# A decoder layer on eight cores: projection weight loads issued from ScalarE, a second bank pair for projection tile 1, and a new order of steps

## The chip, the cores and the metric

The kernel runs as one program on the 8 cores of one Trainium2 chip, cores 0 to 3 on one die and 4 to 7 on the other. Each core works on its own with five engines that run separate instruction streams and meet at semaphores: TensorE (PE, matmuls into PSUM), VectorE (DVE), ScalarE (ACT), GpSimd (POOL) and SyncE (SP, which here only issues DMAs). The metric is the device time of one execution, in microseconds (us), on the slowest core.

## The reference, cut to what matters

```python
def reference(x, fside, ctx, Wq, bq, Wk, bk, Wv, bv, Wo, bo, rand_matrix, lut, gate_idx, up_idx, down_idx):
    x = x + attn(layernorm(x))                      # 4 x 512 x 512 float32
    x = x + expert(layernorm(x), fside, ctx)        # two int8-quantised linears with a SiLU gate
    x = x + ffn(layernorm(x))                       # weights are lut[idx], 16 values, 1376 hidden
    return x
# attn: q, k, v = h @ W.T + b (16 query heads, 8 key/value heads of 32); q and k are rotated by position,
#       normalised to length 1, multiplied by rand_matrix; features sin(p), cos(p);
#       for each position the heads are mixed with each other: out = qp @ (kp^T @ v); then out @ Wo.T + bo
# expert: smooth-quant linear: per-column factor, per-row int8 steps, integer product, twice
# ffn: silu(h @ lut[gate_idx].T) * (h @ lut[up_idx].T) @ lut[down_idx].T
```

## The kernel before

**Work and tiles.** Each core has one of the 4 sequences and computes the 512 rows of the attention and of the quantised layer's column statistics, in 4 tiles of 128 rows; the last layer (the feed-forward part, FFN) is done for the core's own 256 rows. Products that need float32 precision are made of three float16 products (high x high, high x low, low x high), in `product`, line 985.

**Projection.** The weights of q, k and v come as four blocks of 128 x 1024 float32 (512 KB each, step `w_load`, line 439, on SP's DMA queue). ScalarE scales and rounds each block to float16 (`weights`, line 610), and VectorE computes what is left over (`weights`, line 761). A tile of x is normalised (statistics on VectorE, line 753; rsqrt on GpSimd, line 496; shift on VectorE, line 717; the row itself on ScalarE, line 564), transposed on TensorE (`xT`, line 1038) and split in a high and a low part (lines 617 and 781). Then four `qkv` steps per tile, one for each block of weights, add 6 matmuls each to a pair of PSUM banks, banks 0 and 1 of the tile `fb`, and the last one adds the bias (line 1061). ScalarE reads that pair three times: squares (line 623), q and k (line 630), v (line 636). Since all four tiles use the same pair, a tile's first product waits until the three reads of the tile before it are done (lines 1043 to 1046).

**Attention after the projection.** VectorE sums the squares (line 786), GpSimd raises them to the power -1/2 (line 524), VectorE and GpSimd make the two parts of the rotation (lines 796 and 533) and GpSimd adds them (line 514); VectorE scales and transposes (`rot`, lines 802 and 807). TensorE multiplies by the random matrix (`proj`, line 1072), into banks 2 and 3 of `fb`, the pair of the turned rows; ScalarE and VectorE reduce the result (lines 642 and 811) and take the sine (line 646). Then `score` (line 1083), the mask (line 820), `mix` (line 1094), a split (lines 650 and 824), and for all tiles together the output product `wo` (line 1106).

**Decoding the FFN weights.** All along, the 33 chunks of FFN weights are decoded from 4-bit indices: SP loads int32 indices (line 409), ScalarE makes bytes of them (`compact`, line 583) and its own queue stores them to a scratch in DRAM (`spill`, line 588); SP reads them back four times replicated (line 417) for a pair of chunks; VectorE makes 4 feature tiles per pair (`features`, line 749); TensorE runs 4 `decode` steps of 8 matmuls per chunk (line 994), ScalarE reads the result (`high`, line 601), TensorE subtracts it (`remainder`, line 1028), ScalarE reads the rest (`low`). There are 132 decode steps in all. The FFN then needs the decoded weights in their order.

**What sets the order.** Nothing is scheduled at run time. Five strings, one per engine (`MERGE`), list the steps one letter each, and every engine runs its string in order, waiting at each step for its semaphores. In them `x` is a decode step, `F` a remainder, `D` a feature tile, `I` a projection step, `Q` the product with the random matrix, `Z` the output product, `~`, `d`, `e` and `'` the FFN, `A` an index load, `B` compact, `C` on ScalarE the spill and on SP the replicated read, `b` a load of projection weights. A DMA is issued by the sequencer of the engine whose string names it, so it too stands behind the waits of the steps ahead of it. The letter 'setup' at the head of ScalarE's program (line 575) waits until GpSimd has finished its seven clears.

## Time and profile before

| | us |
|---|---|
| median of 3 runs (209.03 to 212.37) | 209.95 |
| the profiled execution | 209.62 |
| span of its slowest core, first to last instruction | 207.8 |
| spans of the eight cores | 202.6 to 207.8 |
| TensorE busy on the slowest core | 178.9 (86%) |
| VectorE busy | 147.4 (71%) |
| ScalarE busy | 103.0 (50%) |
| GpSimd busy | 61.0 (29%) |
| chain that ended last: share of TensorE, VectorE, DMA, ScalarE | 45%, 28%, 11%, 7% |

A busy share is a mean over stages of different kinds. The page of the profile also shows the span in 40 slices, the DMA queues, the chain of waits that ended last, and the costliest groups of instructions; the trace behind it can be asked for any stretch. In a row of the timeline the text in brackets at the end is how long the engine sat idle before the row, and which instruction's end released it. "SPq" and "ACTq" are DMAs issued by SP and by ScalarE.

### The profile page before, as it was taken

To read this page: it belongs to the slowest core of one execution; us is meant where nothing else is said; L and a number is where in the kernel's file an instruction comes from. 1 tells how busy PE (TensorE), PEld (TensorE's weight loads), DVE (VectorE), ACT (ScalarE), POOL (GpSimd) and SP (SyncE) were. 2 spreads that over 40 slices of the span, in tenths; PEclk is the share of its full clock that TensorE was granted. 3 is DMA by queue.
4 is the path that set the end of the run, shared out by engine and by line. 5 is a ranking of instruction groups with operands and counts; after the bars stand their busy time and mean duration, and the time that the engine had idled before them with its cause. 6 is when DMAs were issued, how large, how long until landed. Compare 5 with 4: busy or idle time off the path is not lost.

```text
span 207.8 us, 5466 instructions; the slowest of 8 cores (202.6 to 207.8 us)
## 1 busy us (share of the span) xinstructions
PE 178.9 (86%) x2278; PEld 97.0 (47%) x2280; DVE 147.4 (71%) x281; ACT 103.0 (50%) x176; POOL 61.0 (29%) x55
## 2 busy tenths in 40 slices
PE   0049697999998969989868999999999999999994
PEld 0034253445555534434423434444378776477741
DVE  2178379999999959989999789999926361703202
ACT  2193556654975622285758767686635121223200
POOL 4200499999970000220470001500202110402110
PEclk9999999999999999999995799999999999999999
DMA  5894189978676665998594321700520410000002
GB/s 158 246 310 141 22 178 295 285 230 262 150 210 166 140 234 192 279 290 302 102 282 174 113 92 58 271 6 0 188 95 28 125 40 3 3 0 0 3 0 101
DMA packets 20531, 30.00 MB, mean 144 GB/s; under 512 B 6615, under 2 KB 10840, under 8 KB 20506
## 3 DMA queue, kind: packets, MB, share of 16 engines
q1 hardware_dynamic: 18058, 27.52, 44.2%
q10 hardware_dynamic: 2448, 2.13, 3.1%
q8 instruction: 18, 0.29, 0.6%
q14 instruction: 7, 0.06, 0.1%
HBM read 26.46 MB, written 3.18 MB: 143 GB/s over the span
## 4 chain that ended last, share of the span: by engine, by line
PE 45%; DVE 28%; DMA 11%; ACT 7%; issue 5%; SPq 2%; DVEq 0%; ACTq 0%
PE fb L985 17%; PE cb L994 13%; DVE features L749 9%; PE qb L985 7%; DMA region<-wqkv 4%; DMA idx_raw<-indices 4%; DMA idx_rep<-idx_scr 4%; DVE small L910 2%; PE fb L994 2%; DVE home L937 1%; DVE region L811 1%; PE qb L1094 1%; PE qb L1083 1%; PE cb L1028 1%; ACT home L663 1%
## 5 line engine op out<-in xcount | busy, mean ns | idle before, releaser
L994 PE MATMUL cb<-features,table 128*32 128x512 fp8e5 (+1 forms) x864 | 55.2, 386 | 3.2 <-issue 1.6
L749 DVE TENSOR_SCALAR features<-idx_rep,flip_sb 128x2048 uint16<-128x2048 uint16 (+2 forms) x68 | 49.6, 763 | 4.9 <-PE cb L994 4.7
L994 PEld LDWEIGHTS cb<-features,table 128*32 128x32 f16 x864 | 21.5, 97 | 27.4 <-issue 8.6
L985 PE MATMUL fb<-wqkv_h,xnT 128*128 128x512 f16 x64 | 20.9, 394 | 3.6 <-ACT home L623 1.9
L583 ACT ACTIVATE idx_code<-idx_raw 128x1024 uint8<-128x1024 int32 (+2 forms) x17 | 17.2, 1019 | 8.2 <-DMA idx_raw<-indices 8.2
L964 DVE TENSOR_TENSOR sil<-sil,fb 128x256 f32<-128x256 f32 (+1 forms) x11 | 4.6, 420 | 22.5 <-PE fb L985 21.9
L551 POOL TENSOR_TENSOR home<-sil,home 128x256 f16<-128x256 f32 (+1 forms) x11 | 7.5, 686 | 43.2 <-ACT home L570 43.2
L524 POOL TENSOR_TENSOR rn<-rn,mhalf 128x24 f32<-128x24 f32 x4 | 17.6, 4394 | 0.1
L496 POOL TENSOR_TENSOR rstdq<-rstdq,mhalf 128x1 f32<-128x1 f32 x6 | 4.1, 690 | 39.7 <-DVE rstdq L712 39.7
L985 PE MATMUL qb<-down,home 128*128 128x512 f16 (+1 forms) x66 | 15.6, 379 | 0.0
L985 PE MATMUL fb<-xnT,gate_h 128*128 128x256 f16 (+1 forms) x88 | 15.0, 273 | 0.0
L985 PE MATMUL fb<-xnT,up_h 128*128 128x256 f16 (+1 forms) x88 | 15.0, 273 | 0.0
L1038 PE MATMUL qb<-id,xa 128*128 128x128 f32 x16 | 3.4, 352 | 12.9 <-ACT xa L564 12.9
L985 PE MATMUL fb<-wqkv_l,xnT 128*128 128x512 f16 x32 | 12.6, 395 | 0.0
L985 PEld LDWEIGHTS fb<-wqkv_h,xnT 128*128 128x128 f16 x64 | 6.4, 101 | 12.7 <-issue 3.9
L697 ACT ACTIVATE sil<-fb 128x256 f32<-128x256 f32 (+1 forms) x11 | 4.2, 382 | 16.3 <-PE fb L985 15.7
L994 PE MATMUL fb<-features,table 128*32 128x512 fp8e5 x192 | 12.1, 380 | 0.0
L985 PE MATMUL fb<-xnT,up_l 128*128 128x256 f16 (+1 forms) x44 | 12.0, 273 | 0.0
L985 PE MATMUL fb<-xnT,gate_l 128*128 128x256 f16 (+1 forms) x44 | 12.0, 273 | 0.0
L538 POOL TENSOR_TENSOR small<-small,phalf 128x4 f32<-128x4 f32 x2 | 3.5, 1752 | 28.0 <-DVE small L880 28.0
L533 POOL TENSOR_TENSOR region<-region,sin_sb 128x384 f32<-128x384 f32 x8 | 10.5, 1333 | 2.6 <-ACT region L630 2.4
L570 ACT ACTIVATE home<-sil 128x256 f16<-128x256 f32 (+1 forms) x11 | 4.4, 413 | 12.0 <-DVE sil L964 12.0
(157 smaller groups left out, 343.7 us busy)
## 6 DMA issues: line engine op xcount, KB each, us to landing
idx_raw<-indices SPq DMA_DIRECT2D x31, 256.0 KB, 5.5
idx_rep<-idx_scr SPq DMA_DIRECT2D x15, 512.0 KB, 5.3
region<-wqkv SPq DMA_DIRECT2D x4, 512.0 KB, 9.0
idx_scr<-idx_code ACTq DMA_DIRECT2D x15, 128.0 KB, 3.2
xa<-xperm SPq DMA_DIRECT2D x4, 256.0 KB, 6.6
home<-wo SPq DMA_DIRECT2D x4, 256.0 KB, 5.4
xa<-xnat SPq DMA_DIRECT2D x4, 256.0 KB, 4.4
home<-sideT SPq DMA_DIRECT2D x4, 256.0 KB, 5.9
```

Of the source, the lines that this page charges most:

```text
L496: nc.gpsimd.tensor_tensor(rstd2[a][:, t:t + 1], rstd2[a][:, t:t + 1], mhalf[:, 0:1], ALU.pow).then_inc(rstd_ready[a], 1)
L524: nc.gpsimd.tensor_tensor(rn[:, m % 2], rn[:, m % 2], mhalf[:], ALU.pow).then_inc(rn_ready, 1)
L533: last = nc.gpsimd.tensor_tensor(half(qsin, a), half(q, 1 - a), half_row(sin_sb, m, a), ALU.mult)
L551: nc.gpsimd.tensor_tensor(hT[0:M, 1, m, :], sil[0:M, m % 2, :], hT[0:M, 0, m, :], ALU.subtract).then_inc(h_lo, 1)
L570: nc.scalar.activation(hT[0:M, 0, u, :], sil[0:M, u % 2, :], ACT.Copy).then_inc(h_hi, 1)
L583: nc.scalar.activation(idx_code[:, b % CODES, 0:columns], idx_raw[:, b % RAW, 0:columns], ACT.Copy, scale=float(1 << CODE_SHIFT)).then_inc ...
L697: nc.scalar.activation(sil[0:M, m % 2, :], ffn_bank(2 * m)[0:M, 0:OWN], ACT.Silu, scale=1.0 / WSCALE).then_inc(silu_ready, 1)
L749: V.tensor_scalar(features[:, g % RING, 0:words], idx_rep[:, b % REPS, 0:words], flip_sb[:, m:m + 1], None, ALU.bitwise_xor).then_inc(feat ...
L910: V.tensor_reduce(small[:, 16 + 4 * i + t:17 + 4 * i + t], quant[b].operands[r][i][:, t, :], AX.X, ALU.max, apply_absolute_value=True).the ...
L964: V.tensor_tensor(sil[0:M, m % 2, :], sil[0:M, m % 2, :], ffn_bank(2 * m + 1)[0:M, 0:OWN], ALU.mult).then_inc(h_ready, 1)
L985: last = T.matmul(dst, a, b, start=start and n == 1, stop=stop and n == total)
L994: last = T.matmul(decoded(k)[R * q:R * q + R, 0:columns], table[:, part, m, :], slot[:, pair * q + columns * i:pair * q + columns * i + co ...
```

## The change

Four things change. The four loads of projection weights are issued by ScalarE's queue instead of SP's. Tile 1 of the projection goes to banks 2 and 3 of `fb`, so that the products of tiles 0 and 1 can be open at the same time; tile 2 waits for the reads of tile 0 only, tile 3 for those of tile 2 as before, and the first `proj` step, which writes banks 2 and 3, now waits for the reads of tile 1. Each tile has a semaphore of its own for "projection done", and tiles 0 and 1 both wait for each block of weights. All five strings are new (SP's is shorter by the four letters that went to ScalarE's); the numbers of products, decode steps, remainders and features are the same as before.

```diff
+PROJ_BANK = (0, 2, 0, 0)
 MERGE = {
     "SP": (
-        "aabgcgbbbchahAaAciAliAcAjACAhjlAAjCAAmCAACAAmlkjCmnnlkAmnCnpkAAAAAkCooAAACAoCoAApACCCCACACAAACCfff"
+        "aagcAcAacgcChahAAiAiAljAAhClmAAjCCnAlnjmAnjAmlnAmCkCkAAAkAookoAAACCApAoAACAApCACAACCACAACCCfff"
     "Pool": (
-        "qqqNqMONMONOMNMO22228@@@@8@@@@::ddddddddddd"
+        "qqqNqOMNMONOMNMO22228@@@@8@@@@::ddddddddddd"
...
-    "I": ("qkv", numbers(TILES, KD)), ...
+    "I": ("qkv", [(t, k) for t in (0, 2, 3) for k in range(KD)]), "§": ("qkv", [(1, k) for k in range(KD)]), ...
...
-        qk_psum = fbf[:, 0:NQK]
-        v_psum = fbf[:, NQK:NQKV]
+        qk_psum = [fbf[:, PROJ_BANK[t] * 512:PROJ_BANK[t] * 512 + NQK] for t in range(TILES)]
+        v_psum = [fbf[:, PROJ_BANK[t] * 512 + NQK:PROJ_BANK[t] * 512 + NQKV] for t in range(TILES)]
...
-                elif kind == "w_load":
-                    sp.dma_start(stage_w[m], wqkv[P * m:P * m + P, :]).then_inc(w_in[m], 16)
...
+                elif kind == "w_load":
+                    act.dma_start(stage_w[m], wqkv[P * m:P * m + P, :]).then_inc(w_in[m], 16)
...
                     t, k = b, m
-                    if k == 0 and t:
-                        pe.wait_ge(q_ready, t)
-                        pe.wait_ge(sq_ready, t)
-                        pe.wait_ge(v_ready, t)
+                    if k == 0 and t >= 2:
+                        before = 1 if t == 2 else t
+                        pe.wait_ge(q_ready, before)
+                        pe.wait_ge(sq_ready, before)
+                        pe.wait_ge(v_ready, before)
                     if k == 0:
                         pe.wait_ge(xT_lo, t + 1)
-                    if t == 0:
+                    if t < 2:
                         pe.wait_ge(weights_lo, k + 1)
...
-                        product(fb[:, c, :], ...
+                        product(fb[:, PROJ_BANK[t] + c, :], ...
...
                 elif kind == "proj":
                     if n == 1:
                         pe.wait_ge(setup_v, 2)
+                        pe.wait_ge(q_ready, 2)
+                        pe.wait_ge(sq_ready, 2)
+                        pe.wait_ge(v_ready, 2)
```

**ScalarE, the head of its program.** Before, from the first block of weights to the first compact (`wqkv_h` is the float16 part of a block of weights, `xa` a normalised tile, `xnT` its transposed split):

```order
L610 ACTIVATE wqkv_h<-region 128x1024
L564 ACTIVATE xa<-xa,nmra,rstda 128x512
L606 ACTIVATE bias_h<-region 33x1536
L617 ACTIVATE xnT<-qb 128x4x128
L564 ACTIVATE xa<-xa,nmra,rstda 128x512
L610 ACTIVATE wqkv_h<-region 128x1024 x2
L617 ACTIVATE xnT<-qb 128x4x128
L610 ACTIVATE wqkv_h<-region 128x1024
L630 ACTIVATE region<-fb 128x768
L636 ACTIVATE region<-fb 128x256
L623 ACTIVATE home<-fb 128x768
L583 ACTIVATE idx_code<-idx_raw 128x1024
```

Now, from the load of the activation table on:

```order
L558 ACT_TABLE_LOAD
L602 DMA region<-wqkv 128x1024
L563 ACTIVATE xa<-xa,nmra,rstda 128x512
L611 ACTIVATE wqkv_h<-region 128x1024
L602 DMA region<-wqkv 128x1024
L618 ACTIVATE xnT<-qb 128x4x128
L563 ACTIVATE xa<-xa,nmra,rstda 128x512
L582 ACTIVATE idx_code<-idx_raw 128x1024
L587 DMA idx_scr<-idx_code 128x1024
L602 DMA region<-wqkv 128x1024 x2
L618 ACTIVATE xnT<-qb 128x4x128
L611 ACTIVATE wqkv_h<-region 128x1024
```

The normalising of tile 0 has moved ahead of the first block of weights, the first compact and its spill have moved from behind the three reads of tile 0 to a place ahead of the second block of weights, and the loads of weights 2 and 3 stand behind that spill; the bias has moved behind the second block of weights.

**TensorE, from the third transpose on.** `L1038` is a transpose of a tile of x, `L985` a projection product, `L1061` the bias that ends a tile. Before, the end of tile 1 and the start of tile 2:

```order
L1038 MATMUL qb<-id,xa 128x128 x4
L985 MATMUL fb<-wqkv_h,xnT 128x512
L985 MATMUL fb<-wqkv_l,xnT 128x512
L985 MATMUL fb<-wqkv_h,xnT 128x512 x2
L985 MATMUL fb<-wqkv_l,xnT 128x512
L985 MATMUL fb<-wqkv_h,xnT 128x512
L1061 MATMUL fb<-bias_h,ones 128x512 x2
L1038 MATMUL qb<-id,xa 128x128 x4
L985 MATMUL fb<-wqkv_h,xnT 128x512
```

Now, with the line numbers one or two higher, from the bias that ends tile 0 on (`L995` on `cb` is decoding, `L1029` a remainder; ahead of this stand the 4 steps of tile 0 and the first 3 of tile 1, in turns):

```order
L1063 MATMUL fb<-bias_h,ones 128x512 x2
L1039 MATMUL qb<-id,xa 128x128 x4
L995 MATMUL cb<-features,table 32x512 x32
L986 MATMUL fb<-wqkv_h,xnT 128x512
L986 MATMUL fb<-wqkv_l,xnT 128x512
L986 MATMUL fb<-wqkv_h,xnT 128x512 x2
L986 MATMUL fb<-wqkv_l,xnT 128x512
L986 MATMUL fb<-wqkv_h,xnT 128x512
L1063 MATMUL fb<-bias_h,ones 128x512 x2
L995 MATMUL cb<-features,table 32x512 x16
L1029 MATMUL cb<-gate_h,minus_id 32x512 x4
L986 MATMUL fb<-wqkv_h,xnT 128x512
```

Four decode steps have moved ahead of the last step of tile 1, and two more with a remainder ahead of tile 2; before, decoding began behind tile 2 and its product with the random matrix.

## Rows read from the trace of the kernel before

**Rows 1.** Span and mean granted TensorE clock of two of the cores.

```profile
core 0: 207.8 us, clock 0.984
...
core 4: 202.6 us, clock 1.000
```

**Rows 2.** Stages of core 0: length, busy us (instructions) per engine; then clock, DMA share, GB/s.

```profile
0.00:15.30 15.30, 2.20 (x8) 1.43 (x8) 5.78 (x12) 6.93 (x8) 3.45 (x13) 1.00 0.80 238
15.30:43.50 28.20, 24.79 (x161) 11.24 (x162) 22.27 (x40) 16.00 (x25) 19.03 (x11) 1.00 0.68 195
43.50:78.10 34.60, 32.02 (x776) 17.38 (x772) 31.89 (x41) 19.92 (x32) 17.21 (x8) 1.00 0.68 190
78.10:152.60 74.50, 67.74 (x852) 30.34 (x850) 69.16 (x157) 47.00 (x83) 13.76 (x13) 0.95 0.53 170
152.60:204.80 52.20, 52.12 (x494) 36.58 (x490) 17.54 (x33) 13.10 (x31) 7.51 (x11) 1.00 0.08 24
```

**Rows 3.** GpSimd in order of time, set-up and attention.

```profile
2.80 0.20 POOL L508 MEMSET ones<- 1x128 f16 x1
...
23.28 1.97 POOL L533 TENSOR_TENSOR region<-region,sin_sb 128x384 f32<-128x384 f32 x2 [2.36 <-ACT region L630]
...
59.09 1.81 POOL L514 TENSOR_TENSOR region<-region 128x768 f32<-128x768 f32 x1
```

**Rows 4.** TensorE in order of time: start, us, line, operation, count, idle before.

```profile
11.55 1.09 PE L1038 MATMUL qb<-id,xa 128*128 128x128 f32 x4 [11.55 <-ACT xa L564]
...
24.28 0.38 PE L985 MATMUL fb<-wqkv_h,xnT 128*128 128x512 f16 x1 [1.93 <-ACT home L623]
...
32.37 0.39 PE L985 MATMUL fb<-wqkv_h,xnT 128*128 128x512 f16 x1 [1.44 <-ACT region L630]
...
39.70 3.64 PE L994 MATMUL cb<-features,table 128*32 128x512 fp8e5 x64
```

**Rows 5.** The four weight loads: issue ns min/median/max, first and last start, landing.

```profile
L439 SPq DMA_DIRECT2D region<-wqkv x4: 338/428/432, 1.6 to 4.3; - x4
...
DMA to landing us min/median/max: 7.9/9.0/10.3
```

**Rows 6.** DMA issues of the page: count, KB each, median us from issue to landing.

```profile
idx_rep<-idx_scr SPq DMA_DIRECT2D x15, 512.0 KB, 5.3
...
idx_scr<-idx_code ACTq DMA_DIRECT2D x15, 128.0 KB, 3.2
```

**Rows 7.** ScalarE in order of time, and its DMA queue.

```profile
9.65 1.06 ACT L610 ACTIVATE wqkv_h<-region 128x1024 f16<-128x1024 f32 x1 [7.63 <-DMA region<-wqkv]
10.61 0.80 ACT L564 ACTIVATE xa<-xa,nmra,rstda 128x512 f32<-128x512 f32 x1
...
15.77 0.58 ACT L617 ACTIVATE xnT<-qb 128x512 f16<-128x512 f32 x1
...
24.05 1.07 ACT L583 ACTIVATE idx_code<-idx_raw 128x1024 uint8<-128x1024 int32 x1
25.15 0.34 ACTq L588 DMA_DIRECT2D idx_scr<-idx_code  x1
```

**Rows 8.** VectorE in order of time.

```profile
10.74 1.22 DVE L761 SCALAR_TENSOR_TENSOR wqkv_l<-region,wqkv_h 128x1024 f16<-128x1024 f32 x1 [4.53 <-ACT wqkv_h L610]
...
14.59 0.69 DVE L781 TENSOR_TENSOR xnT<-qb,xnT 128x512 f16<-128x512 f32 x1
...
46.73 1.53 DVE L749 TENSOR_SCALAR features<-idx_rep,flip_sb 128x2048 uint16<-128x2048 uint16 x1
...
63.44 0.94 DVE L802 TENSOR_TENSOR region<-region,rn 128x768 f32<-128x768 f32 x1
```

**Rows 9.** Chain of waits that ended last, one of its pieces: start us, us, what.

```profile
15.34 6.58 PE fb L985 x24
```

**Rows 10.** Costliest groups on the page: busy us, mean ns, idle before.

```profile
L749 DVE TENSOR_SCALAR features<-idx_rep,flip_sb 128x2048 uint16<-128x2048 uint16 (+2 forms) x68 | 49.6, 763 | 4.9 <-PE cb L994 4.7
```

**Rows 11.** ScalarE after the attention.

```profile
87.17 1.06 ACT L583 ACTIVATE idx_code<-idx_raw 128x1024 uint8<-128x1024 int32 x1 [7.39 <-DMA idx_raw<-indices]
```

More of the change, by code:

```diff
@@ L155 @@
     "w": ("bias", numbers(1)), "y": ("turns", numbers(1)), "z": ("out_weights", numbers(KD)),
-    "I": ("qkv", numbers(TILES, KD)), "J": ("square", numbers(TILES)), "K": ("q_out", numbers(TILES)),
+    "I": ("qkv", [(t, k) for t in (0, 2, 3) for k in range(KD)]), "§": ("qkv", [(1, k) for k in range(KD)]), "J": ("square", numbers(TILES)), "K": ("q_out", numbers(TILES)),
     "L": ("v_out", numbers(TILES)), "M": ("length", numbers(TILES)), "N": ("turned", numbers(TILES)),
@@ L338, in decoder_kernel @@
         qkv_ready, sq_ready, q_ready, v_ready, sum_ready, n2_ready, rn_ready = (
-            sem("qkv_ready"), sem("sq_ready"), sem("q_ready"), sem("v_ready"), sem("sum_ready"), sem("n2_ready"), sem("rn_ready"))
+            [sem(f"qkv_ready_{t}") for t in range(TILES)], sem("sq_ready"), sem("q_ready"), sem("v_ready"), sem("sum_ready"), sem("n2_ready"), sem("rn_ready"))
         qn_ready, qT_ready, qcos_ready, qsin_ready, rot_ready = (
@@ L1053, in step @@
                     for c, col in enumerate(columns):
[L1054 removed]
+                        product(fb[:, PROJ_BANK[t] + c, :], [(xnT[:, 0, k, tok], xnT[:, 1, k, tok], wqkv_h[:, k, col], wqkv_l[:, k, col])],
                                 start=k == 0, stop=False)
                     if k == KD - 1:
[L1057 removed]
+                        if t < 2:
                             pe.wait_ge(setup_p, SETUP_P)
@@ L1060, in step @@
                         for c, col in enumerate(columns):
-                            last = T.matmul(fb[:, c, :], ones2[:], bias_h[:, col], start=False, stop=True)
-                        last.then_inc(qkv_ready, 1)
+                            last = T.matmul(fb[:, PROJ_BANK[t] + c, :], ones2[:], bias_h[:, col], start=False, stop=True)
+                        last.then_inc(qkv_ready[t], 1)
                 elif kind == "proj":
```

30 lines of the change are left out of this document (14 added, 16 removed).

## The prediction

> **What bounds the kernel now.** I read the spans of the cores first, then the busy time by stage, then TensorE's gaps one by one. The slowest core takes 207.8 us at a mean clock of 0.984, another 202.6 at full clock [rows 1]; by stages the clock of core 0 is below full only between 78.1 and 152.6, at 0.95 [rows 2]. I leave that loss as it is, since no part of the change concerns it.
>
> The stages [rows 2] end with the first projection product, with the first product of tile 3, with the output product's start, with the FFN's start, and with the last matmul. In the FFN TensorE works 52.12 of 52.20 us. Over 204.8 us it is busy 178.87, and idle by stage 13.10, 3.41, 2.58, 6.76 and 0.08. The change neither adds nor removes a matmul: **its whole effect is what it does to these five numbers**, so I add up idle time. VectorE is close to its limit too, 31.89 of 34.60 in the third stage and 69.16 of 74.50 in the fourth. In the attention GpSimd is the tightest: from its first rotation at 23.28 to its last sum, which ends at 60.90 [rows 3], it has some 35.7 us of work (19.03 and 17.21 in two stages [rows 2], less one small rsqrt ahead).
>
> The gaps near the change: TensorE waits until 11.55 for a normalised tile, tile 1 waits 1.93 and tile 2 waits 1.44 for ScalarE's reads, and decoding begins at 39.70 [rows 4].
>
> **The weight loads on ScalarE's queue.** SP gets four issues of 0.43 back [rows 5]. ScalarE's first issue stands behind its wait for GpSimd's clears, which end at 3.00 [rows 3]; on SP it was at 1.6 [rows 5]. How long the load then takes no row shows. Bounds: 5.3, the median of the other 512 KB transfers [rows 6], and 10.3, the slowest of the four now [rows 5]. I take 6.3, nearer the low end because the three loads that were in flight beside it now come later: landed at 9.3, about where ScalarE used it before, 9.65 [rows 7].
>
> The Trainium skill, "DMA: Bandwidth & Descriptors", section "Issuing engines are not separate DMA queues", says that DMAs of different issuers run on the same 16 DMA engines and interleave, so that a second issuer saves only sequencer time. By that rule the load would keep the 7.9 us that it shows at best now [rows 5] and land at 10.9, 1.6 later, of which the room of 0.9 found below covers a part; the sum would be 208.5.
>
> What follows is a series, because the other loads are placed inside it. On ScalarE the first block's rounding, 1.06, and the transposed tile's split, 0.58 [rows 7], give 10.9; on VectorE the block's rest, 1.22 (from 10.4), and the split's rest, 0.69 [rows 8], give 12.3; then a shift and the normalising of tile 1, 0.80 [rows 7], give 13.3; the first compact, 1.07, and the spill's issue, 0.34 [rows 7], 14.7. Only then do blocks 2 and 3 go out, at 14.7 and 15.1; before, all four were issued by 4.7 [rows 5]. For them I take the low bound, 5.3, since SP stands at its replicated read by then and issues nothing (high bound 10.3): the last block lands at 20.4 and is ready at 22.7 (1.06 and 1.22).
>
> **Two tiles at once.** TensorE transposes tile 1 until 14.4 (13.3 and 1.09 [rows 4]) and then runs four steps of tile 0 and three of tile 1. Four steps took 6.58, slow first ones included [rows 9]; seven at that price end at 25.9, and the last block's 22.7 leaves room for the two steps that need it. So **tile 0 is done at 25.9 instead of 21.9** (15.34 and 6.58 [rows 9]), bias left out in both, 4 us later; but three quarters of tile 1, begun at 24.28 before [rows 4], are done as well. The waits of 1.93 and 1.44 go: tile 2 needs only the reads of tile 0, and the new waits of the first product with the random matrix are for reads some 5 us older.
>
> **Decoding earlier.** The compact runs at 13.3 instead of 24.05 [rows 7]; with 3.2 for the spill and 5.3 for the replicated read [rows 6] the first features can start at about 23.5. Eight decode steps, 3.64 [rows 4], and a remainder now lie ahead of the first product with the random matrix. That product starts at about 38.4 (after 25.9: two transposes of 0.6, 3.64, the last step of tile 1, four of tile 2, two biases), where 39.70 less 1.7 is 38.0 now. The gain of 3.64 there is partly given back: the next pair's features need a spill behind tile 1's reads, and come at 40 to 42.7 (before, 46.73 [rows 8]), so TensorE waits about 1.5.
>
> **GpSimd's chain.** It begins 3.5 later, at 26.8 (25.9, the bias, the read), and with 35.7 of work ends at 62.5 instead of 60.90. VectorE takes up the last tile's result only at 63.44 now [rows 8]. Room of 0.9 is left, so I cost it at nothing; with the cover gone each us of a later tile 0 costs one.
>
> **The sum**, in TensorE's idle time [rows 2]. First stage: idle until 14.4 less two transposes, 12.2 for 13.10: -0.9. Second: 1.1 (waits for blocks 1 and 2 within the seven steps) and 1.5 for 3.41: -0.8. Third: between the last product with the random matrix and the output product there were 11 decode steps and 3 remainders in front of the scores and mixes, now 6 and 2, so the last tile's chain, which leaves TensorE waiting, is shorter: 1.0 for 2.58, -1.6 (bounds 0 and 2.58). Fourth: TensorE gets 75 decode steps instead of 80, 2.3 less at 0.455 each (3.64 by 8 [rows 4]); VectorE, the nearer bound, gets 32 feature tiles instead of 33 between the last residual and the FFN's input, 0.76 less [rows 10]; the difference turns into idle, +1.5 (bounds 0 and 2.3). FFN: 25 decode steps instead of 20, all work. Together -1.8. The profiled execution took 209.62 (span 207.8), so **207.8**; the median of the runs shown, 209.95, is 0.3 above that execution, which I don't add.
>
> **The rivals.**
> A, the late stage gains too. ScalarE waits 7.39 for indices until 87.17 [rows 11], because SP stood before a load that needs the attention's end; in the new order some ten index loads go ahead of that load. If half of the 6.76 goes and nothing is added, it is 3.3 and 3.4 less: 202.9. Against it: VectorE is busy 69.16 of 74.50 there, whatever the indices do. 0.26.
> B, slower: blocks 2 and 3 come late. Their issue now stands behind the first compact, which needs block 0, a normalised tile and two index loads. Should block 0 take 7.9 (landing 10.9, +1.6) and the last block 10.3 after its issue (+5), its rest is ready at 29.3, tile 0 ends at about 31, GpSimd begins at 32 and ends at 67.6, 4.2 after VectorE's 63.44; with the fourth stage's +1.5 that is 215.3. It decides from the point at which the last block lands later than about 22. For it: 7.9 is the shortest of four [rows 5]. Against it: those four were in flight together, and this one would not be. 0.15.
> C, the second bank pair frees nothing: tile 1 waits for blocks of weights instead of banks, GpSimd's later start eats the decode lead, and the idle time only moves: 209.6. 0.17.
> My forecast has the remaining 0.42.
>
> **How the numbers follow.** The time is the likeliest case's, 207.8; its own range is 205.5 to 209.5 (third stage 0 to 2.58, fourth 0 to 2.3, GpSimd's cover). The range for 8 in 10 runs from A's 202.9 to somewhat below B, where only one of its two delays comes: 202.5 to 212.5. A measurement of this kernel can tell about 2%, so faster means below 205.75 and slower above 214.15. Faster: A and the edge of the forecast, 0.30. Slower: B and a little, 0.16. The rest, 0.54, within.
>
> **What would show it.** ScalarE's first rounding at 9.3 (8.3 to 13.3); the fourth block's rounding at about 20.4; tile 0's bias at 26; decoding before 27; the first product with the random matrix at 38; GpSimd's last sum at 62.5; the output product at 75 to 76; FFN start at 148 to 149, with a tail 2.3 longer than 52.2. A fourth block after 23, or VectorE's last rotation waiting for GpSimd, proves B; TensorE idle under 4 us between output product and FFN, A. I am wrong altogether if the clock's loss moves to another stage or grows.

## The result and the profile after

The changed kernel takes **215.62 us** (median of 4, 214.69 to 216.47) beside 209.66 us for the kernel before on the same chip (4 runs, 209.03 to 212.37): ratio 1.0247, 95% interval 1.0176 to 1.0319. The ratios leave disturbed runs out, so they need not be the quotient of the medians. It is slower, by 1.8% to 3.2%; 207.8 had been forecast. The profiled execution took 214.69 us.

Span and mean granted TensorE clock of three of its cores, the answer to [rows 1]:

```profile
core 0: 212.4 us, clock 0.984
core 1: 205.6 us, clock 1.000
...
core 6: 212.9 us, clock 0.982
```

The quickest core lost 3.0 us against the quickest of before (202.6), the slowest lost 5.1 (207.8). Three of eight cores had run at full clock before; now two do. The stages of the slowest core, cut at the same events as [rows 2] (start to end, length, busy us and instructions of TensorE, its weight loads, VectorE, ScalarE, GpSimd, then clock, DMA share, GB/s):

```profile
0.00:15.10 15.10, 1.97 (x8) 1.56 (x9) 5.62 (x19) 5.39 (x6) 3.45 (x13) 1.00 0.67 177
15.10:46.90 31.80, 28.06 (x207) 11.80 (x205) 24.15 (x35) 18.89 (x28) 18.39 (x10) 1.00 0.72 184
46.90:83.60 36.70, 31.09 (x729) 17.41 (x730) 27.92 (x38) 19.40 (x32) 18.55 (x8) 0.95 0.73 218
83.60:155.30 71.70, 64.78 (x810) 29.02 (x810) 68.49 (x157) 45.55 (x80) 14.67 (x13) 0.98 0.52 166
155.30:209.90 54.60, 54.49 (x534) 37.49 (x530) 18.44 (x35) 14.18 (x33) 7.35 (x11) 1.00 0.06 19
```

Length less busy time is TensorE's idle time, in which the forecast was written:

| stage | before [rows 2] | forecast | after, core 6 | last experiment, core 7 |
|---|---|---|---|---|
| 1, to the first product | 13.10 | 12.2 | 13.13 | 13.16 |
| 2, to tile 3 | 3.41 | 2.6 | 3.74 | 2.21 |
| 3, to the output product | 2.58 | 1.0 | **5.61** | 1.81 |
| 4, to the FFN | 6.76 | 8.3 | 6.92 | 6.97 |
| 5, FFN | 0.08 | 0.1 | 0.11 | 0.10 |
| busy | 178.87 | 178.87 | 180.40 | 179.16 |
| sum | 204.8 | 203.0 | 209.9 | 203.4 |

The last column is e18, the last run below. So 3.6 us of the slowest core's 5.1 are idle time, 3.0 of them in stage 3, and 1.5 are busy time. The lower clock explains only some 0.6 of the 1.5, by comparison with cores at full clock: before, it cost 2.2 in stage 4 (67.7 on core 0, 65.5 on core 1); now it costs 1.6 in stage 3 and 1.1 in stage 4 (31.1 and 64.8 on core 6, 29.5 and 63.7 on core 1). The other 0.9 is there at full clock too (178.1 in all on core 1, 176.7 to 177.4 before on the three cores at full clock); where it comes from is not shown. What TensorE does in stage 3 on core 6 (start, us, line, operation, count, idle before):

```profile
73.79 0.33 PE L1088 MATMUL qb<-region 32*32 32x64 f32 x9
78.81 0.42 PE L1088 MATMUL qb<-region 32*32 32x64 f32 x3 [4.69 <-issue]
79.15 1.05 PE L995 MATMUL cb<-features,table 128*32 128x512 fp8e5 x8
80.13 1.93 PE L1099 MATMUL qb<-region 32*32 32x64 f32 x64
```

Inside the last score step, three matmuls before its end, TensorE stops for 4.69 us. "issue" means that it waits for no semaphore; there is none within a step. All eight cores stop at this same matmul: 1.13, 1.18, 1.97, 1.57, 2.50, 1.85, 4.69 and 1.84 us on cores 0 to 7. In the kernel before a stop of the same kind lies in a decode step nearby, on core 0 1.63 us, on three other cores 0.5 to 1.4, on the rest 0.2 or none:

```profile
75.15 0.39 PE L994 MATMUL cb<-features,table 128*32 128x512 fp8e5 x2 [1.63 <-issue]
```

The clock and the DMA share on core 6 during the stop and behind it:

```profile
74.10:78.80 4.70, 0.02 (x2) 0.00 (x0) 0.00 (x0) 0.31 (x1) 0.00 (x0) 0.99 1.01 281
78.80:82.90 4.10, 4.09 (x91) 2.45 (x94) 2.16 (x4) 0.60 (x1) 0.00 (x0) 0.59 0.89 334
```

After 4.7 us of standing still the granted clock is 0.59, nearer the 1.2 GHz than the 2.4 GHz level, for 4.1 us: 64 mixes take 1.93 us there and 1.10 at full clock. The DMA engines are full.

The head, on ScalarE and its queue (answers to [rows 5] and [rows 7]):

```profile
10.33 1.06 ACT L611 ACTIVATE wqkv_h<-region 128x1024 f16<-128x1024 f32 x1 [3.80 <-DMA region<-wqkv]
...
15.13 0.34 ACTq L587 DMA_DIRECT2D idx_scr<-idx_code  x1
15.51 0.95 ACTq L602 DMA_DIRECT2D region<-wqkv  x2
...
21.10 1.06 ACT L611 ACTIVATE wqkv_h<-region 128x1024 f16<-128x1024 f32 x1 [1.69 <-DMA region<-wqkv]
23.53 1.06 ACT L611 ACTIVATE wqkv_h<-region 128x1024 f16<-128x1024 f32 x1 [1.38 <-DMA region<-wqkv]
```

Blocks 2 and 3 go out behind the first spill, and ScalarE waits for both. Tile 0's bias is at 27.37; core 1, the core with the shortest span, has it at 26.06. On core 0 TensorE waits 2.09 us for block 2, and the granted clock is 0.50 between 25 and 28 us: there the late blocks cost clock as well.

### The profile page after: what moved, and what is told of

It is laid out like the page before. It is cut to its first block, busy times and chain, and to the rows that moved or that the text cites. A ratio compares the mean times of both kernels' runs of the same rounds, so it can differ in the third digit from the quotient of the medians.

```text
span 212.9 us, 5469 instructions; the slowest of 8 cores (205.6 to 212.9 us)
## 1 busy us (share of the span) xinstructions
PE 180.4 (85%) x2280; PEld 97.3 (46%) x2280; DVE 145.3 (68%) x281; ACT 103.4 (49%) x176; POOL 62.4 (29%) x55
## 4 chain that ended last, share of the span: by engine, by line
PE 47%; DVE 25%; issue 9%; DMA 9%; ACT 5%; POOL 3%; DVEq 0%; ACTq 0%; POOLq 0%
PE fb L986 20%; PE cb L995 8%; PE qb L986 7%; DVE features L750 6%; DMA idx_rep<-idx_scr 4%; DMA region<-wqkv 3%; DVE small L911 3%; PE fb L995 3%; PE qb L1088 2%; PE qb L1099 2%; PE fb L1077 2%; POOL rstdq L495 1%; DVE xa L837 1%; DVE home L938 1%; DVE x_stats L841 1%
## 5 line engine op out<-in xcount | busy, mean ns | idle before, releaser
L995 PE MATMUL cb<-features,table 128*32 128x512 fp8e5 (+1 forms) x864 | 54.2, 380 | 1.3 <-ACT gate_l L600 0.6
L750 DVE TENSOR_SCALAR features<-idx_rep,flip_sb 128x2048 uint16<-128x2048 uint16 (+2 forms) x68 | 46.7, 720 | 4.6 <-PE cb L995 4.0
L995 PEld LDWEIGHTS cb<-features,table 128*32 128x32 f16 x864 | 21.0, 96 | 25.0 <-issue 5.8
L965 DVE TENSOR_TENSOR sil<-sil,fb 128x256 f32<-128x256 f32 (+1 forms) x11 | 4.6, 417 | 24.0 <-PE fb L986 14.6
L523 POOL TENSOR_TENSOR rn<-rn,mhalf 128x24 f32<-128x24 f32 x4 | 18.3, 4569 | 0.1
L495 POOL TENSOR_TENSOR rstdq<-rstdq,mhalf 128x1 f32<-128x1 f32 x6 | 5.2, 870 | 41.8 <-DVE rstdq L713 41.8
L986 PE MATMUL qb<-down,home 128*128 128x512 f16 (+1 forms) x66 | 16.2, 379 | 0.0
L532 POOL TENSOR_TENSOR region<-region,sin_sb 128x384 f32<-128x384 f32 x8 | 9.4, 1193 | 12.5 <-ACT region L631 12.3
L995 PE MATMUL fb<-features,table 128*32 128x512 fp8e5 x192 | 12.1, 380 | 0.2 <-DVE down L832 0.2
L762 DVE SCALAR_TENSOR_TENSOR wqkv_l<-region,wqkv_h 128x1024 f16<-128x1024 f32 x4 | 4.9, 1226 | 8.2 <-ACT wqkv_h L611 8.2
```

The source lines that it names most:

```text
L495: nc.gpsimd.tensor_tensor(rstd2[a][:, t:t + 1], rstd2[a][:, t:t + 1], mhalf[:, 0:1], ALU.pow).then_inc(rstd_ready[a], 1)
L523: nc.gpsimd.tensor_tensor(rn[:, m % 2], rn[:, m % 2], mhalf[:], ALU.pow).then_inc(rn_ready, 1)
L532: last = nc.gpsimd.tensor_tensor(half(qsin, a), half(q, 1 - a), half_row(sin_sb, m, a), ALU.mult)
L750: V.tensor_scalar(features[:, g % RING, 0:words], idx_rep[:, b % REPS, 0:words], flip_sb[:, m:m + 1], None, ALU.bitwise_xor).then_inc(feat ...
L762: V.scalar_tensor_tensor(out=wqkv_l[:, m, :], in0=stage_w[m], scalar=WSCALE, in1=wqkv_h[:, m, :], op0=ALU.mult, op1=ALU.subtract).then_inc ...
L965: V.tensor_tensor(sil[0:M, m % 2, :], sil[0:M, m % 2, :], ffn_bank(2 * m + 1)[0:M, 0:OWN], ALU.mult).then_inc(h_ready, 1)
```

## Which half of the change costs

Theories: **H**, the order ahead of the output product costs (late tile 0, and what follows from it); **L**, the order behind it costs (25 instead of 20 decode steps in the FFN); **S**, TensorE's stop with no wait costs, and is the fetch of its program behind loaded DMA engines. The expectations of e1 to e3 call the late tile 0 theory 1, S theory 2 and L theory 3. Of a string only the changed stretch is shown; "..." stands for what is left out.

**e4_banks_only**: the kernel before with tile 1 in banks 2 and 3.

```
-    "PE": "ttIIIIIIItItIIIIQ...
+    "PE": "ttIIII§§§t§tIIIIQ...       (§: tile 1, PROJ_BANK = (0, 2, 0, 0))
```

> The kernel before with one part of the change: tile 1 projects into the bank pair 2 and 3, with the waits that go with it; loads on SP and every order as before. Tile 1's products no longer wait for ScalarE's copies out of tile 0's banks. The forecast's term for this was 0.8 to 1.6 us less idle time before GpSimd's chain: 208 to 209.3. A rival: the turn of tile 0's rows, which now waits for tile 1's copies, comes later by the 3 to 4 us that tile 1 takes, GpSimd's first sum with it, and the time rises to 211 to 213.

210.16 us, ratio 1.0006 (0.9961 to 1.0050). The first random-matrix product comes at 34.3 to 36.3 us on the eight cores (before 36.0 to 38.1), the last ends at 66.3 to 68.0 (before 65.3 to 67.4): the gain of some 1.5 is lost within the attention. The banks neither pay nor cost.

**e5_new_head** and **e6_new_late**: the two halves, joined at the output product ("Z"), where both orders have spent the same 32 decode steps.

```
 e5, behind the changed order up to Z:
-    ...ZZZZxFxxxxxxxFFx6xxxxxFxxxx!...
+    ...ZZZZxxFxxxxFxxxxxxF6xxxFxFxx!...      (and so on for SP, ScalarE, VectorE)
 e6, behind the order of before up to Z: the reverse
```

> The changed kernel up to the output product (loads on ScalarE, banks, new order), and from there on the order of the kernel before. If the early half costs (theory H: three steps of tile 1 ahead of tile 0's last one, and a late tile 0, delay everything up to the output product by 1 us on the best cores and by 5 on the others), the time is close to the changed kernel's, 212.5 to 215. If the late half costs (theory L: the FFN stage with 25 instead of 20 decode steps grew by 3.7 us and the middle gave back only 2.2), the time is 1 to 2 us under the changed kernel and the early half is innocent: 209.5 to 211.

> The kernel before up to the output product (loads on SP, one bank pair, old order), and from there on the order of the changed kernel. Theory L: plus 3.7 in the FFN stage, minus 2.2 between output product and FFN: 1 to 2 us over the kernel before, 210.5 to 212. Theory H: equal to the kernel before within 0.7 us.

e5: 213.68, ratio 1.0186 (1.0109 to 1.0264). e6: 212.05, ratio 1.0067 (0.9996 to 1.0138). The two losses, 1.9% and 0.7%, add up to the change's 2.5%. So H carries three quarters, about 3.9 us, and L some 1.4, the latter at the edge of what the interval shows.

## Is it the late tile 0?

**e1_loads_first**: all four blocks ahead of everything on ScalarE.

```
-    "bsvbusBCbbuvwvvsK...
+    "bbbbsvusBCuvwvvsK...
```

> The changed kernel with one edit: all four weight-block loads stand first on ScalarE, ahead of the first normalisation, instead of blocks 1 to 3 behind it and behind the first spill. Theory 1 (late blocks): blocks 2 and 3, issued at 15.5 us, made tile 0 end at 27.9 us and GpSimd's chain end at 65.6; issued by 5 us they land by about 11, tile 0 ends at 23.5 to 24.5, GpSimd's last sum 3 to 4.5 us earlier, and the time falls by 2.5 to 4 us to about 211.5 to 213. Theory 2 (the stall of TensorE in the last score step and the clock that falls behind it are what costs): the head moves as above, but the time stays above 214. Theory 3 (five more decode steps behind the last weights, not the head): tile 0 ends earlier, the start of the FFN products moves by under 1 us, 214.5 to 216.

219.03, ratio 1.0438 (1.0349 to 1.0526): worse. VectorE on core 1:

```profile
16.91 0.23 DVE L725 TENSOR_TENSOR lut_terms<-solve_sb,lut_sb 128x64 f32<-128x64 f32 x1 [3.48 <-DMA lut_sb<-lut]
```

The small lookup table now lands behind 2 MB of weights, at 16.9 us; VectorE prepares it ahead of blocks 1 to 3, and tile 0's bias comes at 28.40 on this core instead of 26.06. None of the three expectations had tile 0 come later.

**e2_loads_on_sp**: the four loads back on SP's queue, all else as changed.

```
-    "SP": "aagcAcAacgc...        "Activation": "bsvbusBCbbuvwvvsK...
+    "SP": "aabgcbbbAcAacgc...    "Activation": "svusBCuvwvvsK...
```

> The changed kernel with the four weight-block loads back on SP's queue at the places they had before; banks and all other orders as changed. Theory 1: blocks land at 8 to 10.5 us as before, tile 0 ends at about 23 to 24.5, the time is within 1 us of the kernel with the loads first on ScalarE, 211.5 to 213.5. If it is the queue as such that costs, not the place behind the spill, this one is clearly faster than the loads first on ScalarE (by 1 us or more). Theory 3: 214.5 to 216.

220.85, ratio 1.0508 (1.0428 to 1.0589), with tile 0's bias at 29.5 to 30.2; on core 1 VectorE waits 4.14 us for the lookup table, until 16.49. The queue as such is not what costs: on either queue, early blocks push out the loads that the new order needs as early.

**e7_tile0_first**: early loads, an early lookup table, tile 0's steps first.

```
-    "PE": "ttI§§I§IItxxxx...  "DVE": "qqrvurHquvrwvv...
+    "PE": "ttIIII§§§txxxx...  "DVE": "qqrrvuvuwvvHqr...
-    "Activation": "bsvbusBCbbuvwvvsK...  "SP": "aagcAcAacgc...
+    "Activation": "bbbbssvuBCvwuvvsK...  "SP": "aagccAcAgac...
```

> The changed kernel with another order of the first steps: all four loads first on ScalarE, both normalisations behind one another, the lookup table loaded earlier and prepared behind the weights on VectorE, and tile 0's four steps on TensorE ahead of tile 1's. Theory H: tile 0 is done at 21 to 23 us instead of 26 to 30, GpSimd's chain and the output product come 3 to 5 us earlier, 210 to 212.5. If GpSimd's chain is not what the output product waits for, the output product moves by under 1.5 us and the time stays above 213.5. The theory of TensorE's stall alone: unchanged, 215 to 217.

220.35, ratio 1.0506 (1.0405 to 1.0606). On core 1 the first compact waits 3.38 us for its indices, to 15.22, and stands ahead of block 1 on ScalarE; the bias is at 26.02, no earlier than in the changed kernel. The run tells nothing on GpSimd's chain, since its head came no earlier.

**e9_old_start** and **e10_old_start_late**: the first 20 us in the order of the kernel before; e10 with the late half as before too.

```
-    "PE": "ttI§§I§IItxxxx...   "Activation": "bsvbusBCbbuvwvvsK...
+    "PE": "ttIIII§§§txxxx...   "Activation": "vswusvvuvBCsK...
-    "DVE": "qqrvurHquvrwvv...  "SP": "aagcAcAacgcChah...
+    "DVE": "qqrvrwuvvvuHqr...  "SP": "aabgcgbbbcAAaccChah...
```

> The changed kernel with only its first 20 us put back: loads on SP's queue and every step up to tile 0's projection (both normalisations, the four weight conversions, the bias, tile 0's four products) in the order of the kernel before; from there on the changed order, with the banks of the change. Theory H (what costs is the late end of tile 0, since VectorE, ScalarE and GpSimd then work through a chain of about 42.5 us up to the last projection): tile 0 ends at 21 to 22 us, the output product starts 3 to 5 us earlier than in the changed kernel, and the time is 207 to 210, with only the late half's 1.4 us left of the loss, or better. If the new order between tile 0 and the output product is itself slower: 212 to 215.

> As the kernel with the old first 20 us, and from the output product on also in the order of the kernel before: of the change only the banks and the order between tile 0 and the output product remain. Theory H: the middle part is shorter by up to 3 us than in the kernel before (42.5 against 45.5 us from tile 0's bias to the last projection on an undisturbed core), 205.5 to 208.5, faster than the kernel before. If the middle part's gain is only the shadow of its late start, 209 to 211.

215.89, ratio 1.0303 (1.0233 to 1.0373), and 215.02, ratio 1.0254 (1.0146 to 1.0362). Tile 0's bias is back at 20.6 to 22.1 in e9, and the output product is no earlier: 78.7 to 85.6. **That the late tile 0 alone sets the output product has fallen**: tile 0 is 5 us earlier here. TensorE's stop is in this run too, 1.0 to 4.3 us on the eight cores. The chain of waits of e9's core 1 shows what took over (start, us, what):

```profile
6.75 9.40 DMA idx_raw<-indices
16.17 1.07 ACT idx_code L584
17.26 1.93 DMA idx_scr<-idx_code
19.20 4.90 DMA idx_rep<-idx_scr
...
33.70 7.60 DMA idx_rep<-idx_scr
41.32 1.17 DVE features L750 x2
```

With the weights first the indices are late, and the new order has put decode steps of the second pair ahead of tile 3.

**e12_tile3_first** and **e13_old_start_tile3** (the same edit in e10): those five decode steps behind tile 3.

```
-    ...IIIQFxxxxxIIUIIQWF...
+    ...IIIQFIIUIIQxxxxxWF...
```

> The changed kernel with one edit on TensorE alone: the five decode steps of the second pair of chunks (42.5 to 44.8 us in the changed kernel) stand behind the projection of tile 3 and the second random-matrix product instead of ahead of them. Theory M (what the early half costs is decode work of TensorE put ahead of the projections: 26 steps ahead of the last random-matrix product, where the kernel before has 21): tile 3's products start 2 to 3 us earlier, the last random-matrix product and the output product 1.5 to 3 us earlier, the time 213 to 214.5. If GpSimd's chain sets the pace (27.6 to 62.1 us without a pause): under 0.7 us earlier, 215 to 216.5.

> The same edit in the kernel with the old first 20 us, the changed middle and the order of the kernel before from the output product on. There tile 0 ends at 21 us already and GpSimd can start. Theory M: the last random-matrix product at 65 to 68 us on most cores instead of 67 to 73, the time 209.5 to 212.5. If the indices (second pair's features at 41 us) hold the chain: no gain, 214 to 216.

219.21, ratio 1.0463 (1.0410 to 1.0515), and 216.79, ratio 1.0351 (1.0323 to 1.0379). Theory M fell as well. From the first to the last random-matrix product 31.9 to 32.8 us now pass in e12; in the changed kernel 28.0 to 28.2. VectorE, core 1 of e12:

```profile
57.96 0.75 DVE L750 TENSOR_SCALAR features<-idx_rep,flip_sb 128x2048 uint16<-128x2048 uint16 x1 [4.26 <-PE cb L995]
```

The ring of seven feature buffers is full: steps that TensorE does later hold up VectorE, which stands in the attention's chain. The early decode steps are no ballast; they keep the ring turning.

## TensorE's stop

**e3_less_dma**: three loads of xnat from 70 to 75 us moved to 63.

```
-    ...AmlnAmCkCkAAAkAooko...
+    ...AmlnAkkkmCCAAAAooko...
```

> The changed kernel with the three loads of xnat that SP issues at 70 to 75 us moved to 63 us, where SP waits for the last V tile: 0.75 MB less in the transfers that fill the DMA engines at 73 to 81 us. Theory 2 (TensorE's stall with no wait in it, 1.1 to 4.7 us inside the last score step, is a fetch of its instructions behind these transfers): the stall shrinks below 1 us on most cores, the granted clock at 78 to 82 us stays near 1, and the time falls by 1 to 3 us, to 212.5 to 214.5. Theories 1 and 3: the stall is there as before, or it hides beside other waits, and the time is 215 to 216.

217.09, ratio 1.0321 (1.0239 to 1.0404). The expectation missed, and told much: the stop stayed, and another, earlier one, of 0.9 to 2.2 us, joined it on all eight cores. Core 4:

```profile
71.90 0.83 PE L1099 MATMUL qb<-region 32*32 32x64 f32 x42 [2.00 <-issue]
72.66 1.48 PE L995 MATMUL cb<-features,table 128*32 128x512 fp8e5 x24
74.15 1.08 PE L1088 MATMUL qb<-region 32*32 32x64 f32 x61
77.18 0.30 PE L1088 MATMUL qb<-region 32*32 32x64 f32 x3 [1.95 <-issue]
```

Between the two stops lie 42, 24 and 61 matmuls, 127, each with its weight load: some 254 instructions. The queue named "instruction" moves one packet of 0.02 MB per such piece. On core 6 of the changed kernel one packet starts between 75.75 and 76.00 (packets, MB, share of 16 engines in these 0.25 us):

```profile
q8 instruction: 1, 0.02, 33.8%
```

33.8% of 16 times 0.25 is 1.35 us. TensorE ran dry at 74.12 and goes on at 78.81, some 1.5 after the packet's end. On core 1 the packet starts at about 71.4 and takes 0.91; TensorE, dry at 72.44, goes on at 73.62, 1.3 after. So the reading is that TensorE stands still because its next piece of program has not come. A piece lasts 3.3 us here (42, 24 and 61 matmuls at their price), so the next one has to be there 3.3 us after the piece before it is entered. On the eight cores the packet started only 1.9 to 5.1 us after that point, took 0.9 to 1.8, and TensorE went on 0.9 to 1.5 us after its end. On core 6 that is 5.1, 1.35 and 1.5, less 3.3: the 4.7 of the stop. The Trainium skill, "Runtime: NRT & Kernel Launch", section "Instruction fetch mechanics", says that each sequencer fetches its program through a DMA queue of its own in blocks of 16 KiB, 256 instructions, and that crossing a block is mostly hidden. The traces agree with the block (one packet for some 254 instructions); the cost they show is 1.1 to 4.7 us for one crossing.

**e8_more_dma**: the kernel before with 1.5 MB of useless transfers.

```
+    for i in range(6):
+        sp.dma_start(sink[i], xnat[0:P, :]).then_inc(sink_in, 16)
     sp.wait_ge(o_lo, TILES)      (the context load)
```

> The kernel before with six transfers of 256 KB from DRAM to DRAM that nothing uses, issued by SP at about 71.5 us where it waits for the context: 1.5 MB more on the DMA engines at 71 to 77 us. Theory S (TensorE's stall without a wait is its next piece of program, fetched by a DMA, behind loaded DMA engines): the stall in the decode step at 73 to 75 us, 0 to 1.6 us in the kernel before, grows to 2 to 5 us on most cores and sits at the same instruction, and the time rises by 1 to 4 us, to 211 to 214. If the stall is not from the DMA load: stall and time as in the kernel before.

220.17, ratio 1.0483 (1.0399 to 1.0568). The time rose, but not for the stated reason: the loads behind the transfers came late, and TensorE's longest gap moved to 95 to 99 us (5.6 to 10.9 us, for ScalarE, which waited 14.6 for indices on core 0). The stop at 73 to 76 is under 1 us on six cores, and on these the packet had started, or was about to within 0.1 us, when SP issued the first useless transfer. On core 4 one transfer went out 0.5 us ahead of the packet, and the stop is 1.63; on core 5 four did, 0.3 to 2.5 us ahead, and it is 2.73, the longest. That goes with S, on two cores.

**e11_quiet_dma** and **e14_quiet_more**: less, and then much less, on the DMA engines in that place.

```
 e11
-    ...AnjAmlnAmCkCkAAAkAooko...
+    ...AnjAmkkklnAmCCooAAAAko...
 e14
+    ...AnjAmkkklnACmooCAAAAko...
```

> The changed kernel with less on the DMA engines around the score steps: the three loads of xnat that SP issues at 70 to 75 us go to 57 us, where the DMA engines idle, and four index loads from 72 to 76 us go behind the side loads at 86 us. Theory S (TensorE's stall is the fetch of its program behind loaded DMA engines): stalls of under 0.5 us on most cores where the changed kernel has 1.1 to 4.7, a granted clock near 1 at 78 to 82 us, the output product 1 to 4 us earlier on the slow cores; the time 212 to 214, unless the later index loads hold the decoding up behind 90 us, which would show as VectorE waiting for indices there. If the stall is as before: not from DMA load.

> The changed kernel with the DMA engines as empty as the order of waits allows while TensorE does the last score steps: xnat's three loads at 57 us, one replication of codes ahead of the last V tile at 63 us instead of 68, the other one and four index loads behind the side loads at 81 to 86 us. Theory S: the packet of TensorE's program starts within 1.5 us of the point where it is needed next, the stall falls below 0.5 us on at least six cores (1.1 to 4.7 in the changed kernel, 0.35 to 2.55 with the half-quiet queue), and from the end of the last random-matrix product to the output product about 7.9 us pass (9.0 to 13.6 in the changed kernel). The late index loads then hold up the decoding behind 90 us, so that the time is 214 to 217 all the same. If the stall stays at 1 us or more on most cores with DMA shares under 0.3, it is not the load of the DMA engines that delays the program.

216.17, ratio 1.0309 (1.0232 to 1.0387), and 217.06 (two executions), ratio 1.0352 (1.0266 to 1.0438). e11's stops are 0.35 to 2.55 us: the two replications at 67 to 70 still lie ahead of the packet. In e14 four cores stop there for 0.58 to 0.90 us and four for 0.31 or less (core 3 stops for 0.86 one piece earlier). TensorE on its core 6:

```profile
72.78 1.08 PE L1088 MATMUL qb<-region 32*32 32x64 f32 x61
74.17 0.30 PE L1088 MATMUL qb<-region 32*32 32x64 f32 x3 [0.31 <-issue]
...
75.30 1.10 PE L1099 MATMUL qb<-region 32*32 32x64 f32 x64 [0.28 <-issue]
```

and the stretch ahead of it there (columns as in the stages above):

```profile
70.00:74.00 4.00, 3.86 (x153) 2.50 (x150) 3.57 (x6) 3.86 (x6) 0.00 (x0) 1.00 0.36 132
```

The clock stays full, and on all cores the output product comes 8.0 to 9.0 us after the last random-matrix product (9.0 to 13.6 in the changed kernel). For all eight cores of each run, with the DMA share taken from the point where the piece before is entered to where TensorE goes on:

| run | DMA share | packet starts after that point, us | stop, us |
|---|---|---|---|
| changed kernel | 0.85 to 1.01 | 1.9 to 5.1 | 1.13 to 4.69 |
| e11 | 0.49 to 0.81 | 1.3 to 3.4 | 0.35 to 2.55 |
| e14 | 0.19 to 0.26 | 1.1 to 1.9 | 0 to 0.90 |
| e15, below | 0.15 to 0.28 | 0.9 to 1.9 | 0 to 1.68 |
| e18, below | 0.21 to 0.30 | 0.9 to 2.0 | 0 to 1.03 |

**S holds**: the less the DMA engines carry, the sooner the packet starts and the shorter the stop. The 0.5 us on six cores that was expected was reached on four. The time did not fall, since the index loads, now at 81 to 86, hold the decoding up: from the end of the output product to the first broadcast of scale factors 14.6 to 17.9 us pass, in the changed kernel 11.6.

## Both causes taken away

**e15_hold_burst**: as e14, but the index loads keep their time; SP only holds them until the last score step is done.

```
-    ...AnjAmlnAmCkCkAAAkAooko...
+    ...AnjAmkkklnACmCAAAAooko...
+    if j == 5:                        (replicate)
+        sp.wait_ge(score_ready, TILES)
```

> The changed kernel with SP's burst moved off TensorE's program without the late indices of the last experiment: xnat's three loads at 57 us, the fifth replication ahead of the last V tile at 63 us, and the sixth, with the four index loads behind it, held by SP until the last score step is done (about 72.5 us; the index loads were issued at 72 to 75.6 in the changed kernel). Theory S: stalls of 0 to 0.9 us and no fallen clock at 78 us, the output product at 77 to 79 us on all cores (77.4 to 83.8 in the changed kernel), nothing later behind it, the slowest core 2.5 to 5 us shorter: 210.5 to 213.5. What is then left over the kernel before is the late half's 1.4 us and the later chain. If the burst only hits the next piece of program or the clock before the FFN stage: 214 to 216.

211.17 us, ratio **1.0113** (1.0014 to 1.0213). The time is as expected, the steps not on every core: stops of 0 to 1.7 us at that place (two over the 0.9 expected), a fallen clock behind the longest (0.95 over stage 3 on core 2), the output product at 77.1 to 80.4 (82.2 to 83.8 on three cores in the changed kernel).

**e16_hold_old_late**: e15 with the late half as before; SP's string is shown against e5's, and the wait in `replicate` is that of e15.

```
-    ...AmlnAmCkCkAAAkApAAAkCoo...
+    ...AmkkklnACmCAAAApAAAkCoo...
```

> The same with the order of the kernel before from the output product on. Theory S and theory L together (halves add up): 1 to 1.5 us under the kernel with the held burst, 209 to 212, the same as the kernel before within 1 us. If the late half of the kernel before needs its indices earlier than SP now issues them: 212 to 214.

214.00, ratio 1.0214 (1.0133 to 1.0294): the second case of the expectation. Behind the output product TensorE waits up to 3.6 us at 90 to 95 us for ScalarE's readout, as in e14. The halves did not add up here, so L's 1.4 us is not a fixed price; the wait for readout suggests that it hangs on when SP issues the indices, which no run takes apart.

**e17_before_xnat**: the kernel before with one load of xnat earlier.

```
-    ...mnnlkAmnCnp...
+    ...mnnklAmnCnp...
```

> The kernel before with one load of xnat issued at 62.8 us, where SP waits for the last V tile, instead of at 67.7: 256 KB less on the DMA engines when TensorE's program is fetched at 72.8. Theory S: the stall in the decode step at 73 to 75 us (1.63, 1.25, 0.53, 1.35 and 0.16 us on five cores, none on three) shrinks by about a half, the time by 0 to 1.5 us: 208 to 210, not to be told from the kernel before unless the slowest core profits. If it only delays the V tile's way through DRAM behind it: 210 to 211.5.

210.96, ratio 1.0023 (0.9971 to 1.0075). Nothing gained in time. At the old place three cores still stop, for 0.5 us, so the stop shrank as expected; but on core 1 one of 2.4 us now ends at 68, two pieces of program earlier. The stops wander with the loads.

**e18_hold_loads**: e15, with blocks 1 to 3 issued right behind the first weight conversion.

```
-    "bsvbusBCbbuvwvvsK...
+    "bsvbbbusBCuvwvvsK...
```

> The kernel with the held burst, and blocks 1 to 3 of the weights issued together behind the first weight conversion, at about 10.3 us, where the DMA engines are busy for 0.42 to 0.68 of the time, instead of blocks 2 and 3 at 15.5 us behind the first spill. Theory 1 in its smaller form (blocks 2 and 3 land too late on seven cores, TensorE waits 0.2 to 2.0 us for them, and the slower cores end tile 0 at 27 to 28.7 us, the quickest at 26.1): they land by about 17, these waits go, tile 0's bias stands at 26 to 27 us on all cores, the chain behind it as much earlier, and the time falls by 1 to 2 us under the held burst alone: 209 to 211. If the loads crowd out the index loads and the lookup table, as the four loads at 3 to 5 us did: tile 0 later than 28 us, 212 to 215.

209.55 us, ratio **1.0023** (0.9977 to 1.0068). ScalarE on core 6:

```profile
10.12 1.31 ACTq L604 DMA_DIRECT2D region<-wqkv  x3
...
15.79 1.05 ACT L613 ACTIVATE wqkv_h<-region 128x1024 f16<-128x1024 f32 x1
...
18.11 1.99 ACT L613 ACTIVATE wqkv_h<-region 128x1024 f16<-128x1024 f32 x2
```

TensorE waits for the late weights on none of the cores (in e15 1.25 to 1.95 us on five); ScalarE waits 0.46 or less for them, in e15 up to 2.85. The last block lands at 16.7 to 19.8. Tile 0's bias is at 24.3 to 26.5 on all cores, the output product at 75.6 to 77.3. The stages of its slowest core, 7:

```profile
0.00:15.10 15.10, 1.94 (x8) 1.56 (x9) 5.60 (x19) 5.47 (x6) 3.45 (x13) 1.00 0.74 190
15.10:45.40 30.30, 28.09 (x206) 12.22 (x203) 24.05 (x34) 18.80 (x28) 18.47 (x10) 1.00 0.69 191
45.40:76.80 31.40, 29.59 (x729) 16.57 (x730) 28.03 (x38) 19.45 (x32) 18.63 (x9) 1.00 0.74 213
76.80:148.80 72.00, 65.03 (x810) 28.86 (x809) 68.41 (x157) 45.64 (x80) 14.67 (x13) 0.98 0.60 181
148.80:203.40 54.60, 54.50 (x534) 37.49 (x530) 18.43 (x35) 14.18 (x33) 7.36 (x11) 1.00 0.06 19
```

The loss is gone: the interval lies wholly under that of the changed kernel, with the late half still as changed. That the two edits together take it away is shown. How it divides, some 1.3% to the stop and its clock and 0.9%, 1.9 us, to the late blocks, is read from e15's ratio, whose interval overlaps with both neighbours, and the earlier loads were not tried without the held burst. What each edit does by itself stands in the traces: the stops shrink in e15, and the waits for the blocks go in e18. None of these versions beats the kernel before.

## Why the prediction was wrong

- **The term that failed is the third stage's, -1.6.** The 2.58 us of idle time there were read as waits for the last tile's chain, which the new order shortens. Of them 1.63 was TensorE's stop on core 0, for which no engine was waited. The change did shorten the chain: in the kernel before the output product comes 9.4 to 9.6 us after the last random-matrix product on the four cores without a stop, in the changed kernel 9.0 on core 1, of which 1.18 is the stop. But it also made SP issue some 2.8 MB in one burst at 68 to 76 us on core 6 (two loads of 512 KB, seven of 256), in front of a piece of TensorE's program. Instead of -1.6 came +3.0 of idle time, and 1.6 of clock in the same stage. The bounds, 0 and 2.58, left a loss out without a reason. No rival had this mechanism; that the clock's loss would move was named as what makes it wrong altogether, and it did move, from the fourth stage into the third as well.
- **Rival B was met, on the slow cores.** Forecast: last block landed at 20.4, tile 0 at 25.9. Core 6: 23.5 and 27.4 (bias); core 1: about 20.4 and 26.1. B was to decide beyond 22, and the step from e15 to e18 puts its price at about 1.9 us, by intervals that overlap. One of its signs came, a fourth block after 23; the other did not, as VectorE's last rotation waits for GpSimd on no core. Its 215.3 lies next to the 215.62 measured, but that is luck: it was added up from a last block 10.3 us after its issue (7.5 on core 6) and a GpSimd that ends at 67.6 (65.6), and had no stop in it. Its 0.15 was low: four of the changed kernel's eight cores start the last block's conversion at 23.35 to 23.83, the others at 19.37 to 21.07. That ScalarE's loads would wait in line behind the spill was seen; that some two fifths of the DMA time at 10 to 15 us then stand empty (share 0.58 on core 6) was not used.
- **Block 0's landing**: 7.3 us after its issue on core 6 and 5.7 to 8.6 on the eight, 6.3 forecast, between the bounds. By the rule of the Trainium skill, "DMA: Bandwidth & Descriptors", section "Issuing engines are not separate DMA queues", it was 7.9; the trace does not decide between the two. The first stage's -0.9 did not come (13.13 for 13.10).
- **The first random-matrix product** came at 39.3 to 44.6 instead of 38.4: late blocks, and a wait of 1.57 on core 6 for tile 2's split on VectorE. The second stage's waits of 1.93 and 1.44 went as forecast, but this one, 1.4 to 1.7 on all eight cores and in e18 as well, took the place of one of them; the sum did not have it.
- **GpSimd's chain**: 27.6 to 64.2 on core 1, forecast 26.8 to 62.5. The room of 0.9 was gone, as the text said it might.
- **The late half**: the tail held, 54.6 for 52.2, forecast 2.3 longer. The fourth stage's +1.5 of idle time did not come in that size: 6.92 for 6.76 on the slowest cores, and 7.0 and 7.3 for 6.0 to 6.5 on cores at full clock, about half of it. e6's 1.4 is the whole late half's price, with an interval that reaches down to nothing.
- **A and C**: A's gain did not come; the waits for indices did go (ScalarE on core 6 waits 1.2 in all, none of it behind the attention), yet stage 4 idles 6.92 us. C's "frees nothing" is what e4 shows of the banks, though the time was not C's 209.6.

In e18, with both disturbances removed, the sum of the slowest core is 203.4 where the forecast had 203.0, but the first and third stage's terms are not those of the forecast (13.16 and 1.81 for 12.2 and 1.0), so this is part agreement, part luck.

What stays open: why a packet of program starts 1.9 us after the piece before it is entered on one core and 5.1 on another, with a DMA share of 0.95 on the first and 0.85 on the second. That the delay follows the load of the DMA engines is shown by e11, e14 and e15; which transfers stand ahead of the packet is not.

## What to carry to other kernels

Idle time inside a step that a trace puts down to no releaser need not be slack of a chain, and an order that shortens the chain may not win it: see first whether all cores stop at the same instruction, and what the DMA engines carry then. Before loads are bunched, look whether small instructions run dense there, since here the engine's program came late when the DMA engines were full. A load issued by a compute engine stands in line behind that engine's waits: place it by the latest of them on the slowest core, and take account of what it pushes out when it goes first.

## What the runs showed of the hardware

- One piece of TensorE's program, some 254 instructions, is one packet of 0.02 MB. At the stops of the changed kernel it takes 0.9 to 1.8 us, and TensorE goes on 0.9 to 1.5 us after its end. A piece of 103 matmuls of 32x64 and 24 of 128x512 lasts 3.3 us.
- After these stops of 1.1 to 4.7 us the granted clock over the next 4 us was 0.58 to 0.71 on five cores and 1.00 on three; the three had stopped 1.13, 1.18 and 1.97 us, but a fourth that had stopped 1.57 fell as well.
